# Moving elementwise work between VectorE and GpSimd in the mixer, and one stage of cross-attention a step later

### What is the reference?

```python
# B, T, D = 8, 64, 256; context (8, 1601, 192); 4 heads of 64
x = x + cross_attention(ctx, layernorm(x), mask)      # keys from ctx, softmax over 1601 + 64
x = x + rwkv6_mixer(layernorm(x))                     # token-shifted projections, decayed attention
x = x + experts(layernorm(x))                         # 16 experts top-4 + 1 shared

# cross-attention, per batch of context
kn   = rmsnorm(k);  attn = softmax(qn @ kn.T + mask);  out = (attn @ v) @ Wo.T
# mixer
S = exp(w_t) * S + k_t v_t;   o_t = r_t @ (S + u * k_t v_t)
o = (o - mean) * rsqrt(var + eps) * gn_weight + gn_bias;  return (o * silu(g)) @ W_o.T
# experts
out = down(silu(x @ gate) * (x @ up))                 # for 16 + 1 experts
```

### What does the change do?

In cross-attention `SUM` becomes NG + 4, so exponentials and context sum of a group run one step later behind its shift; VectorE's evacuations of the sum move from step 2 and 3 of a batch to 3 and 4, and at step 3 the shift now stands behind `key_sums` and `evac_sum`, as it did at step 2. In the mixer the left sides go from GpSimd to VectorE, each directly ahead of the right side of its level; on GpSimd the first expert splits go from ahead of the norm's rates to between and behind them.

```diff
-        SUM = NG + 3
+        SUM = NG + 4
@@ gpsimd
-            pool.wait_ge(kk_evac, 1)
-            for lv in range(1, LEVELS):
-                if lv in (1, 3):
-                    pool.wait_ge(e_act, NT * (lv // 3 + 1))
-                left = lambda v: v.rearrange("p (n s m) -> p n s m", s=2, m=1 << lv)[:, :, 0]
-                pool.tensor_tensor(left(ex[:, lv, :]), left(ex[:, lv, :]), left(rkT), ALU.mult).then_inc(left_ready, 1)
-                pool.wait_ge(left_ready, lv)
@@
-            gate_up_low(0)
-            gate_up_low(1)
-            down_low(0)
             for h in range(2):
                 pool.wait_ge(gn_var, h + 1)
                 ...
                 pool.tensor_tensor(hs[:, 2, part], hs[:, 2, part], neg_half[:, 0:2 * H], ALU.pow).then_inc(gn_r, 1)
+            gate_up_low(0)
             rstd(4)
+            gate_up_low(1)
             rstd(5)
+            down_low(0)
@@ vector, cross-attention
-                if g != 2 and 0 <= u - SHIFT < groups:
+                if g not in (2, 3) and 0 <= u - SHIFT < groups:
                     shift_scores(u - SHIFT)
                 if u < groups:
                     key_sums(u)
-                if g == 2 and 2 <= b <= B + 1:
+                if g == 3 and 2 <= b <= B + 1:
                     evac_sum(b - 2)
-                if g == 3 and 2 <= b <= B + 1:
+                if g == 4 and 2 <= b <= B + 1:
                     evac_latent_out(b - 2)
                 if g == 1 and 1 <= b <= B:
                     max_diagonal(b - 1)
-                if g == 2 and 0 <= u - SHIFT < groups:
+                if g in (2, 3) and 0 <= u - SHIFT < groups:
                     shift_scores(u - SHIFT)
@@ vector, mixer
+            def left_side(lv):
+
+                if lv == 3:
+                    dve.wait_ge(e_act, 2 * NT)
+                left = lambda v: v.rearrange("p (n s m) -> p n s m", s=2, m=1 << lv)[:, :, 0]
+                V.tensor_tensor(left(ex[:, lv, :]), left(ex[:, lv, :]), left(rkT), ALU.mult).then_inc(left_ready, 1)
@@
+            dve.wait_ge(e_act, NT)
+            left_side(1)
             right_side(1)
             dve.wait_ge(a_zero, 1)
             for lv in range(LEVELS):
                 pick_weights(lv)
                 if lv + 2 < LEVELS:
+                    left_side(lv + 2)
                     right_side(lv + 2)
```

### What does the profiler show before the change?

The page is one execution under the profiler, slowest core; times in us unless marked ns, Lnnn a source line. Parts: engine busy times, 40 slices in busy tenths (PEclk is TensorE's granted clock), DMA queues, the critical chain, the costliest instruction groups (busy, mean ns, idle before and its releaser), DMA issues.

```text
span 526.4 us, 6598 instructions
## 1 busy us (share of the span) xinstructions
PE 456.7 (87%) x2146; PEld 358.0 (68%) x2146; DVE 372.4 (71%) x850; ACT 217.5 (41%) x471; POOL 269.9 (51%) x261
## 2 busy tenths in 40 slices
PE   3787787998989989989989989788899787789996
PEld 0464555876877877868778768685366665678885
DVE  5746576787887888878876775533568756887776
ACT  0236443554554545654445534231053025335551
POOL 5454868659568576595685543001372232435550
PEclk9999988799999999999999979896999899989999
DMA  7705970051231501514000000920000000000001
GB/s 237 184 1 135 249 183 2 1 140 49 59 82 49 138 9 44 140 50 96 0 2 0 2 0 7 396 108 0 1 0 1 0 0 1 0 2 2 0 2 40
DMA packets 23590, 31.74 MB, mean 60 GB/s; under 512 B 2674, under 2 KB 19268, under 8 KB 23556
## 3 DMA queue, kind: packets, MB, share of 16 engines
q1 hardware_dynamic: 23556, 31.32, 21.3%
HBM read 30.69 MB, written 0.52 MB: 59 GB/s over the span
## 4 chain that ended last, share of the span: by engine, by line
DVE 30%; PE 29%; POOL 25%; issue 11%; ACT 3%; DMA 1%; SPq 0%; DVEq 0%; POOLq 0%; ACTq 0%
PE bank L565 28%; POOL kr L469 16%; DVE kss L1368 5%; DVE arena L1380 5%; DVE arena L1416 5%; POOL crs L440 3%; POOL split_b L463 2%; DVE kguard L1371 2%; DVE arena L1576 1%; DVE arena L1562 1%; DMA mask_in<-in_p_mask 1%; POOL cve L439 1%; POOL cguard L441 1%; DVE arena L1418 1%; DVE cst L1313 1%
## 5 line engine op out<-in xcount | busy, mean ns | idle before, releaser
L565 PE MATMUL bank<-keyq,split_b 96*128 96x512 f32 (+2 forms) x828 | 198.2, 390 | 14.6 <-DVE split_b L1633 9.7
L565 PEld LDWEIGHTS bank<-keyq,split_b 96*128 96x128 f32 (+2 forms) x828 | 147.3, 196 | 47.8 <-DVE split_b L1633 11.6
L469 POOL TENSOR_TENSOR kr<-kguard,neg_half 128x8 f32<-128x8 f32 (+1 forms) x56 | 87.1, 1555 | 95.4 <-DVE kguard L1371 94.9
L565 PE MATMUL bank<-arena 128*128 128x193 f32 (+4 forms) x528 | 104.7, 343 | 11.7 <-ACT arena L1116 6.9
L565 PEld LDWEIGHTS bank<-arena 128*128 128x128 f32 (+2 forms) x528 | 89.0, 198 | 24.2 <-ACT arena L1116 11.3
L1380 DVE TENSOR_TENSOR arena<-bank,kr 128x512 f32<-128x512 f32 (+1 forms) x56 | 36.6, 653 | 58.0 <-POOL kr L469 58.0
L463 POOL TENSOR_TENSOR split_b<-arena,split_b 98x512 fp32r<-98x512 f32 (+1 forms) x56 | 65.4, 1169 | 7.5 <-ACT split_b L1092 7.5
L1116 ACT ACTIVATE arena<-arena 128x512 f32<-128x512 f32 x48 | 30.2, 631 | 75.5 <-DVE arena L1416 75.5
L1109 ACT ACTIVATE arena<-bank 128x512 f32<-128x512 f32 (+1 forms) x56 | 31.5, 563 | 51.3 <-PE bank L565 51.0
L565 PE MATMUL bank<-split_b,keyq 128*128 128x512 f32 x204 | 49.6, 393 | 0.1
L565 PEld LDWEIGHTS bank<-split_b,keyq 128*128 128x128 f32 x204 | 37.5, 190 | 7.4 <-DVE split_b L1624 0.2
(11 more groups left out here) (216 smaller groups left out, 598.7 us busy)
## 6 DMA issues: line engine op xcount, KB each, us to landing
arena<-in_p_ctxT SPq DMA_DIRECT2D x8, 1200.8 KB, 8.8
arena<-in_ctx SPq DMA_DIRECT2D x16, 576.0 KB, 4.9
arena<-in_p_experts SPq DMA_DIRECT2D x1, 2688.0 KB, 18.2
arena<-in_p_experts SPq DMA_DIRECT2D x1, 2304.0 KB, 12.5
arena<-in_p_experts SPq DMA_DIRECT2D x1, 1536.0 KB, 7.1
X<-in_x SPq DMA_DIRECT2D x1, 512.0 KB, 4.1
arena<-in_t_Wlkv SPq DMA_DIRECT2D x1, 512.0 KB, 8.9
out<-arena SPq DMA_DIRECT2D x4, 128.0 KB, 1.8
```

The costliest lines, as they stand in the source:

```text
L469: pool.tensor_tensor(kr[0:r, n % 2, 0:k], kg_[0:r, n % 2, 0:k], neg_half[0:r, 0:4 * k].rearrange("p (t h) -> p t h", h=H), ALU.pow).then_i ...
L565: return nc.tensor.matmul(out_, l, r, start=start, stop=stop, skip_group_check=shared)
```

### How fast was the old version?

| | before |
|---|---|
| time, median of 3 runs | 528.2 us |
| profiled execution's own time | 528.14 us |
| its span | 526.4 us |
| PE busy | 456.7 us (87%) |
| DVE busy | 372.4 us (71%) |
| POOL busy | 269.9 us (51%) |
| ACT busy | 217.5 us (41%) |
| granted PE clock, mean of the span | 0.958 |
| chain that ended last | DVE 30%, PE 29%, POOL 25%, issue 11%, ACT 3% |

### What was expected?

A serial loop of VectorE and GpSimd was taken to bound cross-attention, VectorE the mixer's levels. 528.2 - 0.5 (drain) - 2.5 + 1.7 (levels) + 0.7 (splits behind the norm) = 527.6, perhaps 0.3 less: 527.3 us, range 523.5 to 530.5.

### What happened to the run time?

Change in run time: -0.58%.

The kernel with the change takes 525.65 us (median of 14 runs, 523.49 to 527.54), the kernel before beside it 528.78 us (14 runs, 526.35 to 531.03): a ratio of 0.9942, with an interval of 0.9918 to 0.9965. That is 3.1 us less, between 1.9 and 4.3 us.

A forecast was written before the change was run, and what follows sets the result against it.

The forecast's parts named there:

- The steady loop gains 0: Cross-attention's repeated steps: a serial loop of VectorE and GpSimd sets them, exponential and context sum lie outside; 0 gained.
- The drain: Cross-attention, last batch: the shift can start ahead of the previous batch's evacuation; about -0.5 us.
- The mixer, levels: Mixer picks: moved splits take 2.5 us away, left sides on VectorE cost 1.7 us; perhaps 0.3 us less besides.
- The mixer, what comes back: Behind the mixer's norm: the moved splits meet the gate and the normalisation of the tokens; about +0.7 us.
- the meeting with the token normalisations: Behind the mixer's norm: moved expert splits run beside the tokens' normalisation; counted with the gate in about +0.7 us.

### Why was the prediction right in its range and wrong in where the gain comes from?

**The measured outcome and its main cause.** The change makes the kernel 3.1 us faster (1.9 to 4.3 us, from 528.78 to 525.65 us), and the gain comes from cross-attention. With that part alone the kernel took 523.9 us, a ratio of 0.9914 (0.9893 to 0.9936); with the mixer's part alone 528.63 us, a ratio of 1.0009 (0.9983 to 1.0036). The main cause inside cross-attention is where VectorE's subtraction of the maximum stands: putting it behind the sums of squares and ahead of the evacuations at steps 2 and 3 of a batch, with exponentials and context sum left where they were, gave a ratio of 0.9948 (0.9927 to 0.9969), as much as the whole change. Its mechanism accounts for about 1.7 us of the 3.1 us; what is known of the rest stands under what stays open.

**"The steady loop gains 0": this is the step that failed.** The prediction took one loop (sums, power, scaling, maximum) for all steps, from a row of step 3. In step 2 the loop was not what set the time. GpSimd has four small operations of the next batch's statistics to do there ahead of its power, and it worked without a pause. One of them, `cguard`, took 0.59 us where VectorE's subtraction overlapped it and 0.26 us where that was already over, and the step fell from 6.07 to 5.75 us. Moving the subtraction of step 2 ahead of the sum's evacuation, and nothing else, gave the same 5.75 us and a ratio of 0.9973 (0.9953 to 0.9992). What the prediction said of step 3 was near: it was to stay at about 4.9 us, since the evacuation arrives where the subtraction was hidden, and it took 4.75 us for 4.91. But it read the 1.9 us between the sums of squares and the scaling as a wait of VectorE for the power. VectorE was idle in 0.61 us of them and worked in the rest, and after the change it isn't idle there at all: in that step VectorE's own work sets the time. Together steps 2 and 3 give 0.5 us for each of batches 2 to 5.

The Trainium skill's "SBUF — State Buffer" page, section "SBUF: two separate sides", says that VectorE and GpSimd share a pair of ports that one instruction holds to its end while the other waits, and it counts VectorE operations with two SBUF inputs among those that take it. The trace agrees for `cguard` (0.59 us beside such a subtraction, 0.26 us without), for the right side of level 4 (4.19 us beside the splits, 1.70 us without) and for the gate (1.14 us and 0.68 us). It does not agree that every GpSimd instruction holds the pair from start to end: after the change the subtraction took 0.69 us wholly inside the 1.49 us of the power `crs`, no longer than alone. The measurement decides.

**The drain, forecast at -0.5 us, measured at -0.6 us, and not by the reason given.** From the last scaling of scores to the last sum, 22.41 us became 21.82 us, and 21.75 us with the cross-attention part alone. The reason given was that the subtraction starts ahead of the previous batch's evacuation. With only the order changed it does so too, and the stretch took 22.81 us. It became shorter only in the kernels with the later exponentials and sum (21.83 us with the old order at step 3). There VectorE waited 0.36 us for TensorE's transposes of the last maximum, and 1.89 us in the kernel before and in the one with only the order changed. The size of this term was right by luck.

**What the later exponentials and the new order cost.** The prediction didn't see that the transposes of the first tokens wait for an evacuation that moved a step: step 5 of batch 7 took 5.40 us for 4.56. Nor did it see that GpSimd's operations at step 2 of batches 6 and 7 meet the earlier subtraction: `cve` took 0.78 us for 0.25 us in batch 6, the power 2.02 us for 1.64 us in batch 7, and those steps grew by 0.5 and 0.4 us, while step 3 of both fell by 0.6 us. From the first scaling of scores to the last, 275.64 us became 272.29 us. But before had 2.58 us more in step 4 of batch 7, in which the granted clock was 0.51 (309 to 316 us); the step took 4.57 us in the kernel with only one subtraction moved, which had full clock there. After had 0.97 us more in step 4 of batch 6, with 0.54 from 273 to 280 us. Without these two the loop is 1.74 us shorter.

**The mixer, levels: forecast -0.8 to -1.1 us, measured -1.3 us.** The mechanism was right: with the splits away, the four operations of level 4 went from 4.19 to 1.70 us, and each left side costs VectorE 0.40 to 0.47 us on the chain. With the splits alone moved, the levels took 17.64 us for 20.38 us; with the left sides on VectorE too, 19.1 us.

**The mixer, what comes back: forecast +0.7 us, mis-sized.** With the mixer's part alone the stretch from the last pick to the second token normalisation grew by 1.4 us, and that normalisation itself by 0.4 us (0.73 to 1.13 us): +1.8 us against -1.3 us. The term that was too small is the meeting with the token normalisations. The prediction named it and left little for it beside the gate's 0.5 us, but the first pair takes 1.68 us for 0.74, since the split is issued directly behind the rate that VectorE waits for. In the profile of the whole change the same stretch grew by 2.9 us, but there the clock was halved for part of it (0.67 from 422.9 to 428 us).

**What stays open.** Counted from the traces, the change is worth about 1.7 us in the loop and 0.6 us in the drain, less 0.5 us in the mixer, together 1.8 us, just below the measured 1.9 to 4.3 us. For the cross-attention part alone the count is 2.3 us, and 4.5 us were measured (3.4 to 5.7). For the order alone it is 2.0 us in the loop less 0.4 us in the drain, and 1.6 to 3.9 us were measured. So each of these kernels gains more than its steps show. The spans of the profiled executions, piece by piece (us):

| | before | whole change | cross-attention part | order alone | mixer's part |
|---|---|---|---|---|---|
| up to the first scaling | 52.5 | 54.0 | 51.8 | 52.6 | 52.5 |
| to the last scaling | 275.6 | 272.3 | 274.9 | 271.9 | 275.7 |
| to the last sum | 22.4 | 21.8 | 21.8 | 22.8 | 22.4 |
| to the first pick | 46.3 | 46.3 | 46.3 | 46.3 | 46.3 |
| to the last pick | 20.4 | 19.1 | 20.6 | 20.6 | 19.1 |
| to the second token normalisation | 18.7 | 21.6 | 18.7 | 18.7 | 20.1 |
| to the end | 90.6 | 90.7 | 88.3 | 90.6 | 90.5 |
| span | 526.4 | 525.7 | 522.3 | 523.4 | 526.5 |

Two things in it are places of the halved clock. Step 4 of batch 7 took 7.12 to 7.15 us in the three kernels whose cross-attention is as before, and 4.57 us in all five where it was changed; these have a halved stretch of 3.4 to 10.2 us around step 4 of batch 6 instead, where that step took between 4.57 and 6.50 us. And the cross-attention part alone is 2.2 us shorter behind the second token normalisation, in the experts, which it doesn't touch. Of this 1.1 us is one small operation of the routing. Before:

```profile
442.95 1.29 POOL L537 TENSOR_TENSOR keyq<-arena,keyq 128x512 fp32r<-128x512 f32 x1 [7.17 <-ACT keyq L1230]
442.99 1.32 DVE L1675 TENSOR_TENSOR gw<-gw 128x64 f32<-128x64 f32 x1
```

and with the cross-attention part alone:

```profile
441.15 0.23 DVE L1675 TENSOR_TENSOR gw<-gw 128x64 f32<-128x64 f32 x1
...
442.67 1.29 POOL L537 TENSOR_TENSOR keyq<-arena,keyq 128x512 fp32r<-128x512 f32 x1 [8.74 <-ACT keyq L1230]
```

The clock there was 0.61 from 438 to 442 us, TensorE was later with the expert's matmuls, the split behind them came later, and so it missed the routing operation. Last, the kernel with the later exponentials and the old order at step 3 adds up to nothing in its steps and drain, was 2.4 us faster (1.3 to 3.5 us), and its profile has full clock from 350 to 364 us, where the kernel before was granted 0.63, which is 3.4 us. So the place of the halved stretches differs between these kernels and is worth as much as the change itself. Only one trace stands for each, and that it is these stretches which make up the rest in most executions is argued, not shown.

The forecast of 527.3 us (range 523.5 to 530.5) holds the measured 525.65 us. But it is a gain of 0.9 us, from the drain and the mixer, where 3.1 us were measured, from cross-attention: the time lies in the range because the range is wide against both, and that is luck.

### What carries over to other kernels?

Before one calls a loop the limit of a software pipeline, take the distances of one repeated instruction over a whole period: where steps differ, each can have its own limit. Here it was GpSimd's queue in step 2 and the loop of VectorE and GpSimd in step 3, which became VectorE's own work after the change. An elementwise operation on VectorE with both inputs in SBUF can be free where it stands and still lengthen a small GpSimd operation on the chain; a new place for two of them in each batch, with the same work, brought as much as the whole change. Work that is deferred behind a short result is issued at the very moment when another engine takes that result, so look at what the receiver does with the same ports.

### What did the runs show of the hardware?

- What a halved clock costs depends on where it falls. With the subtraction of step 2 alone moved, 3.4 us at half clock from 272.3 us on left step 4 of batch 6 at 4.57 us, as at full clock; in the whole change, 6.8 us from 273.4 us on gave 5.53 us; in the kernel before, 6.8 us from 309.1 us on gave 7.15 us for 4.57 in step 4 of batch 7.
- A halved clock can also shorten a chain of other engines: with the cross-attention part alone it delayed a split on GpSimd in the experts, and a routing operation on VectorE (128x64, two SBUF inputs) took 0.23 us for 1.32 us.
- A power on GpSimd (128x8) took 1.64 us with VectorE in its PSUM evacuation at its start, and 2.02 us where a VectorE operation with two SBUF inputs had started 0.16 us before it; the same kind of VectorE operation begun in the middle of a power on GpSimd delayed neither. It matters what runs when the GpSimd operation starts.
